# Second attention: the four heads' values products in one row, a chunk product moved behind them

**Profile.** How to read it: one execution, slowest core, us unless ns; L and a number is a source line. 1 busy time by engine, 2 the same in 40 slices (tenths; PEclk the granted TensorE clock), 3 DMA queues, 4 the chain that set the end, 5 groups by cost and what they waited for, 6 DMA issues and landing times. The chain is left out here.

```text
span 2939.0 us, 52917 instructions
## 1 busy us (share of the span) xinstructions
PE 2440.5 (83%) x15076; PEld 1437.9 (49%) x15077; DVE 2026.8 (69%) x5929; ACT 1304.2 (44%) x2700; POOL 776.5 (26%) x1295
## 2 busy tenths in 40 slices
PE   4999999999998999995445999999999999943491
PEld 3777787777877777774221222222222222222251
DVE  4777777777777777776766777776677776546135
ACT  1555555555555545552220555555455555520250
POOL 3445544445444444452113000000000000000304
PEclk9999999999999999997665999999999999975696
DMA  3000000000000000000114211111111110030112
GB/s 103 11 10 6 10 10 10 10 7 8 10 10 10 10 5 10 10 10 27 43 43 55 28 18 17 17 17 24 27 17 17 17 17 1 1 133 4 44 44 66
DMA packets 96032, 68.79 MB, mean 23 GB/s; under 512 B 50752, under 2 KB 83008, under 8 KB 95296
## 3 DMA queue, kind: packets, MB, share of 16 engines
q1 hardware_dynamic: 88272, 60.82, 10.0%
q0 software_dynamic: 2048, 4.20, 0.5%
q10 hardware_dynamic: 5616, 2.56, 0.3%
HBM read 50.20 MB, written 16.94 MB: 23 GB/s over the span
## 5 line engine op out<-in xcount | busy, mean ns | idle before, releaser
L1447 DVE TENSOR_REDUCE cmax<-ps_q 128x1 f32<-128x512 f32 x1024 | 659.7, 686 | 236.7 <-PE ps_q L1344 235.6
L1309 ACT ACTIVATE pT<-ps_t 128x1024 f32<-128x1024 f32 x512 | 496.4, 1021 | 499.9 <-PE ps_t L1360 499.7
L1371 PE MATMUL ps_o<-pT,vg 128*32 128x512 f32 x2048 | 490.0, 605 | 0.4 <-ACT pT L1309 0.4
L460 ACT ACTIVATE pr<-ps_s,nmax 128x320 f32<-128x320 f32 x512 | 265.5, 523 | 491.1 <-DVE nmax L742 490.3
L1344 PE MATMUL ps_q<-ka,qa 96*128 96x512 bf16 x1024 | 390.3, 400 | 34.8 <-DMA ka<-parts_dram 32.5
L335 PE MATMUL ps_s<-KT,qT 128*128 (+1 forms) x2048 | 326.9, 288 | 0.0
L1360 PE MATMUL ps_t<-qa,ka 128*128 128x512 bf16 x1024 | 303.7, 382 | 13.3 <-DMA qa<-mT 12.6
L1344 PEld LDWEIGHTS ps_q<-ka,qa 96*128 96x128 bf16 x1024 | 91.6, 97 | 447.5 <-DVE cmax L1447 334.8
L335 PEld LDWEIGHTS ps_s<-KT,qT 128*128 128x128 f32 x2048 | 301.3, 203 | 18.3 <-issue 10.6
L567 POOL TENSOR_SCALAR pr<-pr,prec 128x320 f32<-128x320 f32 x512 | 271.4, 543 | 0.0
L1282 POOL COPY vg<-v 128x36 f32<-128x36 f32 (+1 forms) x128 | 20.7, 220 | 911.3 <-PE ps_o L1371 911.2
(11 more groups left out here) (248 smaller groups left out, 3491.3 us busy)
## 6 DMA issues: line engine op xcount, KB each, us to landing
qa<-parts_dram SPq DMA_DIRECT2D x144, 64.0 KB
ka<-parts_dram SPq DMA_DIRECT2D x144, 64.0 KB
gV<-gk_dram SPq DMA_DIRECT2D x66, 128.0 KB, 2.9
parts_dram<-part SPq DMA_DIRECT2D x16, 384.0 KB, 2.8
w<-in_w SPq DMA_DIRECT2D x2, 2048.0 KB, 10.6
xg<-xs_dram SPq DMA_DIRECT2D x40, 64.0 KB, 1.8
xs_dram<-zeros SPq DMA_DIRECT2D x39, 64.0 KB, 2.1
ys_dram<-yo ACTq DMA_DIRECT2D x39, 64.0 KB, 1.6
```

Of the source, the lines that this page charges most:

```text
L460: e = act.activation(pr[:, p % 2, a * KEYS:(a + 1) * KEYS], ps_s[p % 2][:, a, 0:KEYS], ACT.Exp, bias=nmax[:, p % 2, a:a + 1], scale=1.0, a ...
L1309: act.activation(pT[:, step % 2, 2 * k:2 * k + 2, :], ps_t[k][:, :, :], ACT.Exp, scale=SCALE1).then_inc(t_exp, 1)
L1371: mm = pe.matmul(ps_o[32 * a:32 * a + 32, :], vg[:, hg % 2, kb, a, :], pT[:, step % 2, a, :], start=(kb == 0), stop=(kb == KB - 1), skip_g ...
L1447: dve.tensor_reduce(cmax[:, a, k, h:h + 1], ps_q[bank(s, ("c", c))][:, :], AX.X, ALU.max, negate=True).then_inc(unit_read, 1)
```

**Starting point.**

| what | value |
|---|---|
| time, median of three | 2947.1 us |
| span of the profiled execution | 2939.0 us |
| TensorE busy in the span | 2440.5 us, 83% |
| VectorE busy | 2026.8 us, 69% |
| ScalarE busy | 1304.2 us, 44% |
| 1800 to 2520 us (within the second attention): TensorE busy | 710.37 of 720 us |
| the same stretch: VectorE, ScalarE busy | 514.83 us, 368.01 us |
| the same stretch: granted TensorE clock | 1.00 |

**Task.**

```python
q = _rope(split(x @ Wq + bq)); k = _rope(split(x @ Wk + bk)); v = split(x @ Wv + bv)
scores = jnp.einsum('bhnd,bhmd->bhnm', q, k) / jnp.sqrt(jnp.float32(d))
weights = jax.nn.softmax(scores, axis=-1)
inter = jnp.einsum('bhnm,bhmd->bhnd', weights, v)
```

**Patch.** The values products of heads 0, 1 and of heads 2, 3 were two calls with one chunk after each. They are now one call for all four heads, and the two chunks follow it. The products, their operands and the semaphores stay.

```diff
                 scores(s, hg, step, 1)
                 some(1, step)
-                for heads in ((0, 1), (2, 3)):
-                    if step:
-                        values(s, hg, step - 1, heads)
-                    elif not first:
-                        values(s - 1, hg - 1, STEPS - 1, heads)
-                    some(1, step)
+                if step:
+                    values(s, hg, step - 1, range(G))
+                elif not first:
+                    values(s - 1, hg - 1, STEPS - 1, range(G))
+                some(2, step)
                 if not last and step in TURN_M:
                     turn_m(s, TURN_M[step])
```

**Forecast.** The prediction took TensorE to bound the second attention until VectorE becomes the limit. From 2947 us, 224 us off TensorE less 38 us back to VectorE, net 186 us, gave 2760 us, range 2735 to 2797 us.

**Outcome.** Change in run time: -6.3%.

The changed kernel takes 2760.91 us (median of four runs, 2758.89 to 2763.63) against 2946.27 us for the kernel before beside it: a ratio of 0.9365, 95% interval 0.9343 to 0.9388, so 185 us less. The forecast was 2760 us.

What follows compares the result with a forecast made beforehand.

Steps and rivals of the forecast that it cites:

- Four heads cost what two cost: Second attention, values products: four adjacent heads hold TensorE about 1.00 us, as one pair does, so a step sheds 0.99 us.
- 224 us off TensorE: Second attention: 209 steps with values each shed 1.07 us, one pair and some switching, giving 224 us by TensorE alone.
- 38 us given back to VectorE: Second attention: VectorE becomes the limit for 2 to 3 us per set, 15 x 2.5 = 38 us of the saving.
- the splitting of the maxima: VectorE in the second attention: an extra duty of 1.14 us on top of the five maxima of a step.
- the reads of the turned output: VectorE in the second attention: reads of transposed outputs come on top of the maxima; no size of its own.
- bursts of three chunks for three banks: Second attention: chunks now come three in a row for three banks, costing some waits; no separate size in the 38 us.
- Five maxima: VectorE in a five-chunk step: 3.07 us at 0.61 us each, against 3.06 us of TensorE after the change.
- The 2.5 us a set: Second attention: estimated VectorE limit per set, from 2 to 3 us, taken for 15 sets.
- The rival: Second attention: four heads take twice a pair, chunk bursts wait 0.3 us a step, 3010 us; chance of slower 0.02.

**Why the prediction was right.**

**The cause.** The kernel fell from 2946.3 to 2760.9 us because the values products of four heads, when they are adjacent and each writes 32 output rows of its own, run side by side and hold TensorE about as long as one head does: 1.00 us against 0.98. With a chunk product (scores for the next set) between the two pairs of heads that time was paid twice a step. Two runs isolate it. With a product of only 32 columns (and all 128 rows) put between the pairs, 0.12 us long, the kernel took 2975.6 us: the whole gain was lost to something that costs next to nothing itself. With the four heads adjacent but all writing the same 32 rows, they took 3.55 us in place of 1.00, and the kernel 3291.2 us.

The Trainium skill states the rule behind this: "TensorE: Matmul & The Clock Gate", section "Why this matters for your kernels", says that products with few output rows run concurrently when their outputs start at different multiples of 32 PSUM partitions, as each then has a column group of the array to itself, with 2.38x measured for three. The traces agree: four with output rows of their own took 1.00 us, four on the same rows 3.55 us. Of the interruption, "TensorEngine Tiling (Array Packing)", section "Key Properties", says that changing the tiling mode drains TensorE; the 32-column product between two pairs, with 0.98 us for the pair behind it, is what such a drain would look like, though no run here separates the drain from the mere order of the products. Nor does a run tell whether it is the columns of the array or the output rows that two products must not share, or whether a product between the pairs that writes 32 rows only would do the same harm.

**Four heads cost what two cost.** The forecast took this from the last set of the kernel before, which has no chunks and so had already run in the new order: four heads and 1.00 us to the next product. It held in the stage's other sets: 2186.36 to 2187.36. It holds for one to four heads: with three heads together and one apart the kernel took 2949.7 us, that of before, the three holding TensorE for 0.99 us and the one for 0.98.

**224 us off TensorE.** The forecast was 209 steps of 1.07 us. Four-chunk steps, where VectorE has slack, went from 3.91 to 2.84 us, which is 1.07. With the maxima halved in both kernels, which leaves TensorE few waits, the change was worth 223.3 us, and 221.2 us within the second attention.

**38 us given back to VectorE.** The forecast was an estimate of 2 to 3 us a set, for the splitting of the maxima, the reads of the turned output, and bursts of three chunks for three banks. Relieving VectorE by halving the maxima (each reads 256 of 512 columns) gained 46.1 us on the changed kernel and 9.6 us on the one before; the difference is 36.5 us, 2.4 us a set. The traces agree: within the second attention the relief was worth 35.0 us in the changed kernel and 0.3 us in the one before, and the rest lay ahead of the first set in both. It shows as 1.16 us in the step of the split, in which TensorE waits 1.09 us for a maximum, as 0.36 us where the output is turned (3.89 against 3.53), and as 0.09 us in each ordinary five-chunk step (3.15 against 3.05 to 3.06). The Trainium skill's "TensorEngine Tiling (Array Packing)", section "PSUM Bottleneck", says that once tiling has sped TensorE up, the reading of PSUM may become the limit; the trace agrees in part: VectorE's reads held TensorE up for 35.0 us, about half of it in the one step of each set that meets the split.

**Readings that were a little off.** Five maxima were put at 3.07 us, from a row of six that took 3.68 us. That divides the full length of the last one in as well; the starts of maxima that do not wait lie 0.60 us apart, so five need 2.99 us, less than the 3.05 us of TensorE. The ordinary step is 0.09 us longer than TensorE's work not by VectorE's rate but by the hand-over of banks: VectorE waits for the first of three chunks in a row, and the fourth chunk waits for the bank of that first one. The forecast named these bursts but gave them no term of their own; with one of the chunks moved ahead of the four heads the kernel took 2748.7 us, 12 us less. The 2.5 us a set had no sum behind it, so that it came within a few us of the measured total is partly luck. The rival, four heads taking twice a pair in the new surroundings at 3010 us, did not occur in any step.

**What to carry to other kernels.**

Products that write only 32 output rows each should be issued in unbroken runs, each with output rows of its own: the price is that of a run (0.98 to 1.00 us here for one to four), and one full-width product between them, even one of 0.12 us, makes two prices of one. Filler work for TensorE belongs between such runs, not in them. Before forecasting a reorder, look in the trace for a stretch (the first or last round, an epilogue) that already runs in the new order; and then work out the next engine's load per step, since it can take over once the first has shrunk, with its rare extra duties first: here one step in 16 lost 1.16 us to the split. Where several products go out at once for few banks, follow one bank around too: which product waits for it, and when is it freed?

**What was not expected.**

The 32-column product itself was cheap, 0.12 us from its start to the next, yet it did the same harm as a full chunk product (0.32 us in the same place). The number of heads in a run hardly showed: 0.98 us for one, 0.98 to 0.99 for two, 0.99 for three, 1.00 for four. And four heads that wrote the same 32 rows took 3.55 us, 0.89 each, less than four times the 0.98 us of a head that stands alone. Their rows start 0.43 us apart, but the product behind them starts 0.53 us after the last row, so about 0.1 us of each run is its end.
